# A fused attention block: one middle stage ahead of the loop instead of two, weights loaded in four groups, and new places for the side work in the loop

**Profile.** The page is one execution under the profiler, slowest core; times in us unless marked ns, Lnnn a source line. Parts: engine busy times, 40 slices in busy tenths (PEclk is TensorE's granted clock), DMA queues, the critical chain, the costliest instruction groups (busy, mean ns, idle before and its releaser), DMA issues.

```text
span 3295.9 us, 105884 instructions
## 1 busy us (share of the span) xinstructions
PE 3046.0 (92%) x43840; PEld 1912.1 (58%) x43840; DVE 2078.6 (63%) x5324; ACT 1532.5 (46%) x3511; POOL 1518.6 (46%) x1442
## 2 busy tenths in 40 slices
PE   2799999999999999945999999999999999999998
PEld 1466666666666666633566666666666666666555
DVE  5344444444444444423777887788778877888786
ACT  0133333333333333321555555556555655555555
POOL 0555555555555555505344453445354535453540
PEclk7999999999999999976999999999999999999999
DMA  5777777777777676651333343433333333333331
GB/s 132 155 164 166 165 161 164 162 163 166 165 165 164 153 163 160 145 136 48 99 84 101 96 112 85 112 89 109 88 109 95 103 95 105 92 102 95 100 76 35
DMA packets 304438, 402.33 MB, mean 122 GB/s; under 512 B 187884, under 2 KB 207212, under 8 KB 303960
## 3 DMA queue, kind: packets, MB, share of 16 engines
q1 hardware_dynamic: 278736, 384.83, 47.7%
q10 hardware_dynamic: 25224, 10.74, 1.6%
HBM read 150.05 MB, written 16.52 MB: 51 GB/s over the span
## 4 chain that ended last, share of the span: by engine, by line
PE 38%; DVE 12%; SPq 3%; issue 1%; ACTq 1%; DMA 1%; ACT 0%; POOL 0%; DVEq 0%
DVE a_mx L1580 8%; PE a_pv L1791 8%; PE a_ex L1766 7%; PE a_mx L1750 6%; PE a_ex L1769 6%; PE a_pj L1803 4%; PE a_pj L1833 3%; PE a_pj L1840 2%; SPq L1298 2%; PE a_pj L1821 1%; DVE a_pair_max L1580 1%; SPq L1283 1%; DVE a_act_t L1638 1%; PE a_ex L1778 1%; DVE a_act_t L1644 1%
## 5 line engine op out<-in xcount | busy, mean ns | idle before, releaser
L1580 DVE CUSTOM_DVE_ANT_0 a_mx<-a_mx,a_mask_f 128x500 f32<-128x500 f32 x1536 | 1000.3, 708 | 317.6 <-PE a_mx L1750 315.7
L1467 ACT ACTIVATE a_probs<-a_ex 128x448 f32<-128x448 f32 x1536 | 724.2, 545 | 491.5 <-PE a_ex L1769 489.9
L987 DVE TENSOR_REDUCE a_neg_max<-a_mx 128x1 f32<-128x1500 f32 x256 | 440.5, 1721 | 505.7 <-PE a_mx L1012 505.7
L1769 PE MATMUL a_ex<-a_stack_q,a_stack_k 112*128 112x224 bf16 (+1 forms) x3072 | 550.9, 260 | 0.0
L935 ACT ACTIVATE a_probs<-a_ex 128x448 f32<-128x448 f32 x768 | 363.3, 549 | 399.0 <-PE a_ex L1024 399.0
L1766 PE MATMUL a_ex<-a_i,a_stack_m 120*128 120x448 bf16 x1536 | 547.3, 356 | 0.0
L1365 POOL TENSOR_SCALAR a_mask_f<-a_mask_f 128x1500 f32<-128x1500 f32 x32 | 127.5, 3986 | 706.7 <-DMA a_mask_f<-in_amask 706.6
L1078 PE MATMUL a_pj<-a_ctxt,a_w_sb 128*128 128x512 f32 (+1 forms) x768 | 375.5, 612 | 44.8 <-DVE a_identb L956 38.1
L1064 PE MATMUL a_pj<-a_w_sb,a_ctxt 128*128 128x256 f32 (+1 forms) x1536 | 384.9, 393 | 5.9 <-ACT a_v_sb L919 2.7
L1769 PEld LDWEIGHTS a_ex<-a_stack_q,a_stack_k 112*128 112x128 bf16 (+1 forms) x3072 | 301.7, 98 | 144.1 <-issue 0.7
L1750 PE MATMUL a_mx<-a_stack_k,a_stack_q 48*128 48x500 bf16 x1536 | 342.9, 380 | 38.9 <-DVE a_pair_max L1580 35.4
(11 more groups left out here) (132 smaller groups left out, 3837.1 us busy)
## 6 DMA issues: line engine op xcount, KB each, us to landing
a_stack_k<-a_k_parts SPq DMA_DIRECT2D x384, 375.0 KB
a_ctxt<-in_ctx_t SPq DMA_DIRECT2D x64, 1500.0 KB, 6.6
a_stack_k<-a_mask_p SPq DMA_DIRECT2D x256, 164.1 KB
a_stack_k<-a_k_parts SPq DMA_DIRECT2D x1536, 23.4 KB
a_mask_f<-in_amask SPq DMA_DIRECT2D x64, 328.1 KB
a_kmask<-in_kmask SPq DMA_DIRECT2D x32, 187.5 KB, 7.6
a_stack_q<-q_stack SPq DMA_DIRECT2D x64, 84.0 KB
q_stack<-a_q_parts SPq DMA_DIRECT2D x192, 28.0 KB, 1.9
```

The lines of the kernel that those rows point to most:

```text
L987: nc.vector.tensor_reduce(neg_max[w % 2][:, pair:pair + 1], mx[:, :, 0:CH], AX.XY, ALU.max, negate=True).then_inc(s_mxd, 1)
L1467: nc.scalar.activation(probs[t % NP][:], ex[slot % 3][:, 0:COLS], ACT.Exp).then_inc(s_exp, 1)
L1580: nc.vector.tensor_tensor_reduce(out=mx[j][:, 0:CH], in0=mx[j][:, 0:CH], in1=mask_f[x][:, c * CH:(c + 1) * CH], scale=1.0, scalar=-3.40282 ...
L1769: mm = nc.tensor.matmul(dst[:, g * 4 * LQ:(g + 1) * 4 * LQ], stack_k[s][0:ROWS_EXP[g], g, keys], stack_q[s][0:ROWS_EXP[g], 4 * g:4 * g + 4 ...
```

**Starting point.**

| what | before |
|---|---|
| time, median of 3 | 3291.38 us |
| the profiled execution's own time | 3297.73 us |
| its span | 3295.9 us |
| TensorE matmul busy | 3046.0 us (92%) |
| VectorE busy | 2078.6 us (63%) |
| ScalarE busy | 1532.5 us (46%) |
| GpSimd busy | 1518.6 us (46%) |
| mean granted TensorE clock | 0.974 |

**Computes.**

```python
# layer 0 (16 heads of 16), after its attention:
out = out @ cproj_w + cproj_b
hidden = out + residual
y = layer_norm(hidden, ln2_w, ln2_b)
y = jax.nn.gelu(y @ fc_w + fc_b, approximate=True)
y = y @ proj_w + proj_b
x = hidden + y
# layer 1 (32 heads of 8, 8 key heads):
q = x @ Wq + bq
k = ctx @ Wk + bk
v = ctx @ Wv + bv
scores = einsum('bkgld,bksd->bkgls', q, k) / sqrt(8) + mask
attn = softmax(scores)
out = einsum('bkgls,bksd->bkgld', attn, v) @ Wo + bo
x = out + x
x = (x - mean(x)) * rsqrt(var(x) + eps) * gamma + beta
```

**Patch.** Ahead of the loop only the middle of pair 0 is left; the middle of pair p + 1 (its first step, the sums, one pair earlier) now runs within pair p, where before it was the middle of pair p + 2. The weights and constants, before waited for as a whole, are loaded in four groups (keys and values, middle, MLP and queries, last), and each user waits for its own group; ScalarE issues the middle's and the MLP's ahead of the constant rows. The first context is issued after the first weights. The first queries are stored, and the keys of the first two units loaded, by the queues of SyncE and ScalarE together. In the loop the projections, transposes, middle and last stages stand in other groups; behind those whose result VectorE reads, one group has no side work. GpSimd makes the first mask before the loop and the residual ahead of the keys.

```diff
-    KV_AT = ({0: 0, 3: 1, 7: 2}, {1: 0, 3: 1, 5: 2})
-    T_AT = ({11: 0, 12: 1, 14: 2}, {6: 0, 7: 1, 10: 2})
-    MID = {"sums": 1, "o_t": 4, "cproj": 9, "y_t": 13, "fc0": 18, "fc1": 20, "proj": 25, "x_t": 28, "q": 30}
-    MID_FIRST = {"sums": 1, "o_t": 2, "cproj": 3, "y_t": 6, "fc0": 7, "fc1": 8, "proj": 12, "x_t": 13, "q": 14}
-    LAST = {"sums": 5, "o_t": 8, "oproj": 15}
+    KV_AT = {0: 0, 4: 1, 5: 2, 18: 0, 19: 1, 20: 2}
+    KV_FIRST = {1: (0, 0), 3: (0, 1), 5: (0, 2), 11: (1, 0), 15: (1, 1), 16: (1, 2)}
+    T_AT = {9: 0, 10: 1, 11: 2, 21: 0, 22: 1, 23: 2}
+    T_FIRST = {18: 0, 19: 1, 20: 2}
+    MID = {"sums": -2, "o_t": 1, "cproj": 2, "y_t": 6, "fc0": 7, "fc1": 8, "proj": 13, "x_t": 15, "q": 16}
+    MID_FIRST = {"sums": 0, "o_t": 2, "cproj": 4, "y_t": 6, "fc0": 7, "fc1": 8, "proj": 12, "x_t": 13, "q": 14}
+    LAST = {"sums": 24, "o_t": 27, "oproj": 28}
...
         def middles(p, stage, at):
-            if p < 0:
-                return tuple(m for m in range(2) if MID_FIRST[stage] + 15 * m == at)
-            return (p + 2,) if MID[stage] == at and p + 2 < PAIRS else ()
+            ahead, when = (2, MID[stage] + 32) if MID[stage] < 0 else (1, MID[stage])
+            first = (0,) if p < 0 and MID_FIRST[stage] == at else ()
+            return first + ((p + ahead,) if when == at and 1 <= p + ahead < PAIRS else ())
+
+        def projections(b, at):
+            if b < 0:
+                return (KV_FIRST[at],) if at in KV_FIRST else ()
+            return ((b + 2, KV_AT[at]),) if at in KV_AT and b + 2 < B else ()
+
+        def transposes(b, at):
+            if b < 0:
+                return ((0, T_FIRST[at]),) if at in T_FIRST else ()
+            return ((b + 1, T_AT[at]),) if at in T_AT and b + 1 < B else ()
...
-                   (bkv[0:64, :], d["bk"][:]), (ident[:], d["ident"][:]), (i2[:], d["i2"][:])]
+                   (bkv[0:64, :], d["bk"][:]), (ident[:], d["ident"][:])]
         mid_weights = [(gather0[:], d["gather0"][:]), (bv0[:], d["bv0"][:]),
                        (wc[:], d["wc"].rearrange("(k p) n -> p k n", p=128)), (bc[:], row(d["bc"], D)),
-                       (lw[:], d["lw"][:]), (lb[:], d["lb"][:]), (bp[:], row(d["bp"], D)), (bf[:], d["bf"][:]),
+                       (lw[:], d["lw"][:]), (lb[:], d["lb"][:])]
+        mlp_weights = [(bp[:], row(d["bp"], D)), (bf[:], d["bf"][:]),
                        (wf[:], d["wf"].rearrange("(k p) n -> p k n", p=128)),
                        (wp[:], d["wp"].rearrange("(k p) n -> p k n", p=128)), (bq[:], d["bq"][:]),
-                       (wq[:], d["wq"].rearrange("(k p) n -> p k n", p=128)), (gather1[:], d["gather1"][:]),
-                       (bv1[:], d["bv1"][:]), (wo[:], d["wo"].rearrange("(k p) n -> p k n", p=128)),
-                       (bo[:], row(d["bo"], D)), (ga[:], row(d["gamma"], D)), (be[:], row(d["beta"], D))]
+                       (wq[:], d["wq"].rearrange("(k p) n -> p k n", p=128)), (i2[:], d["i2"][:])]
+        last_weights = [(gather1[:], d["gather1"][:]), (bv1[:], d["bv1"][:]),
+                        (wo[:], d["wo"].rearrange("(k p) n -> p k n", p=128)), (bo[:], row(d["bo"], D)),
+                        (ga[:], row(d["gamma"], D)), (be[:], row(d["beta"], D))]
         MEMSETS, BASES = 11, 7
         q_rows = d["q_stack"]
+
+        def store_queries(eng, p, tiles):
+            x = p % 2
+            eng.wait_ge(s_qs, p + 1)
+            for m in tiles:
+                for r in range(6):
+                    eng.dma_start(q_rows[m, :, r, :, p * S:(p + 1) * S],
+                                  q_parts[x][:, Q_PART[r], m, :]).then_inc(s_qst[x], 16)
+
+        def load_keys(eng, w, groups):
+            s, u, n = w % 4, w % UB, w // UB
+            eng.wait_ge(s_kp, 8 * (n + 1))
+            wait(eng, s_scored, SLOTS * (w - 3))
+            for g in groups:
+                first = PROD[g].start
+                for r in range(6):
+                    eng.dma_start(stack_k[s][first + r:first + 48:6, g, 0:LK],
+                                  k_parts[n % 2][16 * u + g:16 * u + 16:2, K_PART[r], :]).then_inc(s_stack[s], 16)
+
         block = ctx.enter_context(nc.Block())
 
...
-            load_ctx(0, 0)
+            load_middle(0)
             sp.wait_ge(s_base, BASES)
             for dst, src in weights:
                 sp.dma_start(dst, src).then_inc(s_weights, 16)
-            for p in range(2):
-                load_middle(p)
+            load_ctx(0, 0)
...
+            load_middle(1)
             sp.wait_ge(s_init, MEMSETS)
             sp.wait_ge(s_rows, 16 * 24)
 
-            for b in range(-2, B):
+            for w in range(2):
+                load_keys(sp, w, range(1))
+            store_queries(sp, 0, range(1))
+            for w in range(2):
+                load_rows(w)
+            for b in range(-1, B):
                 p = b // 2
                 for u in range(UB):
                     w = UB * b + u
-                    if u == 0 and b % 2 == 0 and p >= 0 and p + 1 < PAIRS:
-                        store_queries(p + 1)
                     if u == 0 and batch_in(b + 3) and b + 3 >= 2:
                         wait(sp, s_kd, NCH * (b + 2))
                         load_ctx(b + 3, (b + 3) % 2)
-                    if b == -2 and u == 3:
-                        store_queries(0)
-                    if unit_in(w + 4):
-                        load_stack(w + 4)
+                    if u == 0 and b % 2 == 1 and p >= 0 and p + 1 < PAIRS:
+                        store_queries(sp, p + 1, range(KT))
+                    if 2 <= w + 4 < NU:
+                        load_keys(sp, w + 4, range(HK))
+                        load_rows(w + 4)
...
-            pool.wait_ge(s_mid_w, 16 * len(mid_weights))
-            for p in range(2):
-                bias_x(p)
+            bias_x(0)
+            split_mask(0)
...
+                if b % 2 == 0 and p + 1 < PAIRS:
+                    bias_residual(p + 1)
+                if batch_in(b + 2):
+                    split_keys(b + 2)
+                if b % 2 == 1 and p + 2 < PAIRS:
                     bias_x(p + 2)
                 if b % 2 == 1 and p >= 1:
                     scale_y(p - 1)
-                if batch_in(b + 2):
-                    split_keys(b + 2)
-                if b % 2 == 0:
-                    for m in ((0, 1) if p < 0 else (p + 2,)):
-                        if m < PAIRS:
-                            bias_residual(m)
...
         @block.scalar
         def _(act):
+            for dst, src in mid_weights:
+                act.dma_start(dst, src).then_inc(s_mid_w, 16)
+            for dst, src in mlp_weights:
+                act.dma_start(dst, src).then_inc(s_mlp_w, 16)
             for x in range(4):
                 for g in range(HK):
                     act.dma_start(stack_k[x][NEG[g], g, 0:LK], d["ones"][0:3]).then_inc(s_rows, 16)
                     pad = PAD[g].stop - PAD[g].start
                     act.dma_start(stack_k[x][PAD[g], g, 0:LK], d["ones"][4:5].to_broadcast([pad, LK])).then_inc(s_rows, 16)
-            for dst, src in mid_weights:
-                act.dma_start(dst, src).then_inc(s_mid_w, 16)
+            for dst, src in last_weights:
+                act.dma_start(dst, src).then_inc(s_last_w, 16)
...
+                if p < 0 and at == MID_FIRST["q"] + 1:
+                    store_queries(act, 0, range(1, KT))
+                for n, c in projections(b, at):
+                    copy_kv(n, c)
+                for n, c in transposes(b, at):
+                    copy_values(n, c)
+                if p < 0 and at == MID_FIRST["proj"]:
+                    load_keys(act, 0, range(1, HK))
+                if p < 0 and at == max(KV_FIRST) + 1:
+                    load_keys(act, 1, range(1, HK))
...
-            dve.wait_ge(s_mid_w, 16 * len(mid_weights))
```

More of the change, by code:

```diff
@@ L1198, in fused1 @@
         s_weights, s_mid_w = sem("weights_loaded"), sem("middle_weights_loaded")
+        s_mlp_w, s_last_w = sem("mlp_weights_loaded"), sem("last_weights_loaded")
         s_init, s_base, s_rows, s_identb = sem("init_done"), sem("base_set"), sem("constant_rows_loaded"), sem("identb_done")
@@ L1276, in load_middle @@
                 sp.dma_start(x_in[x][0:S], d["x"][p * S:(p + 1) * S, :]).then_inc(s_in[x], 16)
[L1278 to L1284, removed]
             def store_out(p):
@@ L1288, in store_out, with load_rows @@
                 sp.dma_start(d["out"][p * S:(p + 1) * S, :], y1[p % 2][0:S]).then_inc(s_outst[p % 2], 16)
-            def load_stack(w):
+            def load_rows(w):
                 s, u, n = w % 4, w % UB, w // UB
                 x, p = n % 2, n // 2
[L1293 to L1299, removed]
                 sp.wait_ge(s_qst[p % 2], 192 * (p // 2 + 1))
@@ L1398, in bias_x @@
                 pool.wait_ge(s_in[x], 32 * (p // 2 + 1))
+                pool.wait_ge(s_mid_w, 16 * len(mid_weights))
                 wait(pool, s_hid, p - 1)
@@ L1403, in bias_residual @@
                 pool.wait_ge(s_hid, p + 1)
```

(18 more changed lines are left out.)

**After the run.** Slower: a run takes 1.5% more time than it did.

The changed kernel took 3344.26 us (median of 4 runs, 3342.87 to 3345.46), against 3293.28 us for the kernel before in the same comparison: ratio 1.0149, 95% interval 1.0129 to 1.0168. It is 51 us slower. The profiled run has a span of 3341.1 us against 3295.9 us.

What follows compares the result with a forecast made beforehand. The prediction took two phases to bound the kernel: the front, a chain over all engines, and the loop, paced by TensorE. Its sum was 3291 - 48 + 11 - 10 = about 3244 us, range 3218 to 3268.

Steps and rivals of the forecast that it cites:

- The front: Ahead of the loop: earlier ScalarE start, query split and storing bring the first exp scores some 48 us earlier, near 1527.
- The middle stage moved into the loop: In the loop, behind a nearly full TensorE: the second middle stage's work goes back in, estimated at 11 us at full clock.
- The loop: Transposes behind the MLP projection waited 14.3 us for VectorE's bank read; a free group there was to gain 10 us.
- The way to a slower kernel that was named: In the loop, crowded neighbouring groups let VectorE or ScalarE starve TensorE, 4 us in each of 15 pairs: about 3300 us; slower 0.05.

**Why the prediction was wrong.**

The forecast was 3244 us (3218 to 3268), faster; the kernel took 3344.3 us, 51 us more than before. The step that failed is the loop's: the forecast gave the free groups a gain of 10 us and no price.

**The main cause.** (A pair of batches runs as 32 groups of work, numbered 0 to 31; a stage is tied to a group.) In the loop the change puts VectorE's side work where TensorE has next to none. VectorE reduces each group's max scores out of three banks, so TensorE can be ahead of it by one group only. A group without side work takes TensorE 2.3 us, VectorE needs 1.9 us for its reductions, and most of whatever else it has there TensorE must wait out. Two places of the changed kernel do this, and they are not alike:

- Groups 29 to 31 got the norm of the last stage. TensorE stands for 1.7 us in group 31, and its clock falls to half in or right behind that wait at 14 of the 15 passes from one pair to the next, so that the projection of group 0 runs in part at half speed. Groups 31 and 0 together take 11.0 us instead of 7.1. With the last stage moved to groups 18 to 21, and the second batch's projections behind it, the changed kernel took 3274.5 instead of 3344.3 us, 70 us less and 0.65% faster than the kernel before, and these two groups took 7.1 us again.
- Behind group 17 stands the query split, together with the split of a unit's maxima. TensorE stands for 1.5 us in group 18, and the clock fell behind it 5 times. Here the place beside GpSimd counts as well: the split's last three operations took 3.3 us together, with GpSimd splitting a mask at the same time, and 1.2 us in the kernel before, with GpSimd idle. The 2.1 us between them are more than the wait. No run took GpSimd's work away, so how much of this wait is its doing is not shown. Moving these three operations one group later, and nothing else, took the changed kernel to 3306.7 us, 38 us less; both moves together took it to 3287.3 us only.

In the kernel before, the last stage put late (sums in group 23, norm in groups 29 to 31) took it from 3294.5 to 3368.9 us, 74 us more, about half of it in groups 31 and 0. So the placement made the kernel slower. The front didn't, and neither did the compressed middle stage as such, which the variant of 3274.5 us kept.

**The front: right in size, with parts that balance.** The forecast was that ScalarE would start near 1462 us, held by its own DMA issues, the queries be split near 1503 us, the first max scores start near 1514 us and the first exp scores near 1527 us, 48 us earlier. They came at 1459.0, 1492.8, 1507.4 and 1522.1 us, 53.0 us earlier, of which 3.3 us are layer 0's. ScalarE's issues were over at 1454.8 us; what held it to 1459.0 us was the first projection, which had waited for its context until 1455.1 us. From ScalarE's start to the queries the chain took 33.8 us instead of 43.6, 7 us less than the forecast had it, and from the queries to the first exp scores 29.3 us where the forecast had 24. So the close agreement is in part luck.

**The middle stage moved into the loop: right in kind, a little too dear.** It was put at 11 us. In the kernel before, the next-to-last pair, which has no middle stage to run, kept TensorE busy for 96.5 us, the others for 105.8 us, so a stage costs 9.3 us of TensorE. (The pair itself was only 7.4 us shorter, 101.2 against 108.6 us, since TensorE waited 1.9 us more in it.)

**The loop: here it failed.** The step "With a free group there most of it goes. I count 10 us" took the gain and left out the price. The 14.3 us that TensorE waited for VectorE behind the MLP projection did go, and 5.9 us behind the query projection came. But a free group frees only TensorE; what VectorE still has to do there, the forecast put at nothing. The loop took 98.2 us more where the forecast had it at about 1 us more (11 - 10). What the traces show of it:

- 29.3 us more idle TensorE (77.3 against 48.0 us);
- 9.3 us for the stage;
- about 40 us for 84.5 us more at half clock (87.2 against 2.7 us). The price is read from the pairs between the first and the last two: the groups that ran wholly at full clock add up to a pair of 112.3 us, the mean pair took 114.9 us with 5.5 us at half clock, so the half clock cost 47% of its time;
- about 20 us inside runs of matmuls that count as busy: at full clock too, TensorE was busy for 107.2 us of a pair instead of 105.8. What waits there is not shown; the weight loads of the max scores waited 60 us more for VectorE.

The four come to about 99 us.

The Trainium skill, page "TensorE: Matmul & The Clock Gate", section "Terms", puts the penalty of half clock at half of the time spent in it, which would give 42 us for the 84.5 us, as an estimate; the rows agree closely, with the 47% above and with tiles 0.75 us apart at half clock and 0.40 us at full.

**The way to a slower kernel that was named was right in part, with a wrong size and a small chance.** The forecast said that crowded places would let VectorE or ScalarE starve TensorE, 4 us in each pair, 3300 us in all, at a chance of 0.05 for slower. TensorE was starved by VectorE, and a pair took 6.2 us longer (108.6 to 114.8). But the larger loss came where TensorE's work was thin and not crowded, in group 31. The half clock, the largest single part, and VectorE's longer operations beside GpSimd the forecast didn't have at all.

**What to carry to other kernels.**

When one engine runs a step ahead of another over a few buffers, judge side work group by group: the group with the lagging engine's extra work needs enough work of the leading engine beside it. A free group behind an event that VectorE reads does remove the wait for the bank. In the kernel before, with the last stage put late, leaving no such group ahead of the MLP projection cost 42 us. But the lagging engine's extra work should then stand in groups with long TensorE work (70 us less in the changed kernel) or be parted over two groups (38 us less). The two did not add here, as the parted work fell into a group that the other move had emptied. Ask also what runs beside it: an operation's length taken from one place of a kernel need not hold at another, as the 0.39 and 1.3 us of the same query operation show. Look at the granted clock of each stretch of a full loop: behind the 1.7 us wait of group 31, the next group was 2.0 us longer on average.

**What the runs showed of the hardware.**

I had not expected waits this short to cost clock. In the kernel before, the loop had no half clock after its start, with 2.8 us of idle TensorE a pair in pieces of at most 1.02 us, but for one of 1.34 us. In the changed kernel the idle pieces in one group 31 were 1.20, 0.26 and 0.25 us within 2.5 us, and the clock fell to 1.2 GHz in or behind group 31 at 14 of 15 passes between pairs, for 3.4 us or 6.8 us each time. The same is not sure to happen each time: the wait in group 18 did it in only 5 pairs, and the single piece of 1.34 us before, with two of 0.26 us behind it, not at all. Where the half clock then lies matters: in group 0 it lay on a key and value projection in float32, whose matmuls took 658 ns on average over the loop, against 585 ns before.

The Trainium skill, page "TensorE: Matmul & The Clock Gate", section "A second HAM failure mode: psum-queue depth-cycling", tells of a kernel that cycles through PSUM banks, in which short idle times between groups of matmuls made the clock swing between the two levels. The traces here agree: 19 such falls in the loop, all at the two places where TensorE waits for a bank of max scores.

Some VectorE operations took several times as long while GpSimd worked. The second of the last three of the query split took 385 ns before, with GpSimd idle in all 14 pairs, and 1321 ns after, with GpSimd busy in all 15. The norm's last operation took 2.4 us on average before, beside GpSimd's work on the masks in nearly every pair, and 0.40 us after. Others did not change: the reduction of a max-score tile took 708 ns in both kernels. Before, the long operations stood in groups 18 to 24 beside long TensorE work, and TensorE idled for at most 0.4 us in any of these groups, but for the 1.9 us of group 19 in the one pair without a middle stage.
